# A two-expert routed layer on one core: weights loaded ahead of the routing, copied on chip for four tiles, and matmuls without use in TensorE's waits

## The chip, the cores and the metric

The kernel runs on one core of one Trainium2 chip, as one program. The metric is the device time of one execution in microseconds. Three runs of the kernel before took 91.97, 92.24 and 93.18 us, so the median is 92.24 us. One more execution was profiled; its own time is 92.72 us.

## The reference

`x` is (4, 256, 128): 1024 rows of 128 numbers. The reference first adds to every row a rotated copy of itself. The rotation comes from two unit quaternions (32 of them side by side) and a gate per component, and since the gate is constant along the sequence, the Fourier transform and its inverse cancel. The second layer is a mixture of experts:

```
x = x + rotate(x)                                        # one 128x128 matrix for all rows
gate = rms_norm(x) @ wg_W + wg_b + (cond @ gg_W + gg_b)  # 8 experts
w, i = top_k(softmax(gate), 2)                           # two experts for each row
h1 = relu(x @ W1[e] + b1[e]);  h2 = relu(h1 @ W2[e] + b2[e])   # 128 -> 256 -> 256
out = h2 @ W3[e] + b3[e]                                 # 256 -> 128
x = x + sum over the two experts of w * out
```

## The kernel before, in words

There are 1024 rows with two experts each, so 2048 pairs of row and expert. The kernel sorts the pairs by expert and computes them in 23 tiles of 128 pairs (`NJ` = 16 + 7, since an expert's last tile may be partly filled). Each tile uses one expert's weights, 128 x 1029 floats (514.5 KB) in one buffer of eight, `w[0]` to `w[7]`.

**The opening and the routing** (until about 22 us). SP loads `quats` and the two halves of `x`. TensorE transposes `x` (L547) and multiplies it by the rotation matrix (L556) into three PSUM banks, called `x1`. ScalarE copies these banks to SBUF (L314), VectorE makes the norms, the gates, the two best experts of each row and the number of every row's place in the sorted order. `x1` is stored to DRAM twice (L228), with one of the row's two softmax weights as a 129th column: `x1`, whose rows in SBUF are 136 wide, and `x1_two`, whose rows are 129 wide. So the second store reads one unbroken run in each partition and the first does not. TensorE counts with `chosen_bf` (L568 to L571) and turns one-hot matrices (`is_p`, made by VectorE, GpSimd and ScalarE) into the list of pair numbers, `pair_i` (L581, then L498 on VectorE). Another chain on VectorE ends in `expert_i` (L495), the expert of every tile, and `first_i` (L504), its first pair.

**The gathers.** GpSimd waits until both stores have landed and `pair_i` is there (`x1_stored` 32, `pair_ready`), and then issues 16 indirect DMAs of 128 rows each (L284, `xg`). Meanwhile SP, from `expert_i` on, loads for each tile the weights of its expert straight from DRAM (L236); the first eight at once, later ones when the tile that held the buffer is done (`os_ready`).

**The main loop.** In each step TensorE does the second layer of one tile (L603, 8 passes), the first layer of the next (L611, 4 passes), the third of the one before (L619, 4 passes), and the transpose of one more gathered group (L590); VectorE copies that transpose to `xs` (L508). ScalarE and VectorE apply bias and ReLU, one half each (`h1`: L356 and L518, `h2`: L352 and L514). Finished groups are transposed back (L629), weighted, and scattered by GpSimd (L289). At the end SP reads the two results of each row, VectorE adds them (L531) and SP stores them.

Each engine runs its own list in the order of the program and stops at a wait; SP, ScalarE and GpSimd issue DMAs from their lists.

Of the kernel before, what the change touches and what calls it, by code (L numbers as in the profile page):

```python
# [29 lines left out]
ALU = mybir.AluOpType  # L30
ACT = mybir.ActivationFunctionType
X = mybir.AxisListType.X

P = 128
B, S, H = 4, 256, 128
E, M, TOPK = 8, 256, 2
C, D = 4, H // 4
T = B * S
# [27 lines left out]
NW = 8  # L66


def build(nc, d, out):
# [5 lines left out]
    with ExitStack() as ctx:  # L75
        def sb(name, shape, dt=F32):
            return ctx.enter_context(nc.sbuf_tensor(name, shape, dt))

        def sem(name):
            return ctx.enter_context(nc.semaphore(name))  # L80
# [4 lines left out]
        quats = sb("quats", [2 * C + 1, D + C * QCOLS])  # L85
        w = [sb(f"w{i}", [P, W_COLS]) for i in range(NW)]
# [27 lines left out]
        x1_two = sb("x1_two", [P, NT, H + 1])  # L114
# [68 lines left out]
        small_in, quats_in = sem("small_in"), sem("quats_in")  # L183
        w_in = [sem(f"w_in{i}") for i in range(NW)]
# [27 lines left out]

        def has(tile):
            return 0 <= tile < NJ
# [5 lines left out]
        def _(sp):  # L220
# [4 lines left out]

            sp.wait_ge(weights_ready, 2)
            for k, rows in enumerate((x1, x1_two)):
                sp.dma_start(x1_rows[k * T:(k + 1) * T, :].rearrange("(p t) h -> p t h", t=NT), rows[:, :, 0:H + 1]  # L228
                             ).then_inc(x1_stored, 16)

            sp.wait_ge(expert_ready, 1)
            for j in range(NJ):
                e = sp.value_load(expert_i[0:1, j:j + 1], min_val=0, max_val=E - 1)
                if j >= NW:
                    sp.wait_ge(os_ready, j - NW + 1)
                sp.dma_start(w[j % NW][:, :], d["weights"][bass.ds(e, 1), :, :].rearrange("o p n -> (o p) n")  # L236
                             ).then_inc(w_in[j % NW], 16)
# [55 lines left out]
        def _(act):  # L293
# [18 lines left out]
            def x1_out(i):  # L312
                act.wait_ge(x1_done, i + 1)
                a.activation(x1[:, XB * i:min(XB * i + XB, NT), :], x1_bank(i), ACT.Copy).then_inc(x1_act, 1)  # L314

            x1_out(0)
            x1_out(1)
# [12 lines left out]
            for i in range(len(ps_x1)):  # L330
                ts = slice(XB * i, min(XB * i + XB, NT))
                a.activation(x1_two[:, ts, 0:H], x1_bank(i)[:, :, 0:H], ACT.Copy).then_inc(x1_again, 1)
# [4 lines left out]
            act.wait_ge(slots_ready, 1)  # L337
            act.wait_ge(consts_ready, CONSTS)
# [6 lines left out]

            act.wait_ge(first_ready, 1)
# [23 lines left out]
        def _(dve):  # L370
# [88 lines left out]
            dve.wait_ge(x1_again, len(ps_x1))  # L459
            for k, rows in enumerate((x1, x1_two)):  # L460
                v.tensor_tensor(rows[:, :, H], top_exp[:, :, k], top_sum[:, :], ALU.mult).then_inc(weights_ready, 1)
# [34 lines left out]

            dve.wait_ge(inv_done, 1)
            v.tensor_copy(pair_i[:, :], ps_inv).then_inc(pair_ready, 1)  # L498
# [35 lines left out]
        def _(pe):  # L534
            mm, tr = nc.tensor.matmul, nc.tensor.transpose

            pe.wait_ge(quats_in, 16)
# [3 lines left out]
            ins.then_inc(q_sel, 1)  # L541

# [21 lines left out]
            ins.then_inc(gb_done, 1)  # L564

# [6 lines left out]
            ins.then_inc(rank_done, 1)  # L572

# [9 lines left out]
            ins.then_inc(inv_done, 1)  # L583

# [8 lines left out]
            gathered_rows(0)  # L593
            for s in range(-1, NJ + 2):
# [12 lines left out]
                if has(s + 1):  # L607
                    pe.wait_ge(w_in[(s + 1) % NW], 16 + 16 * ((s + 1) // NW))
                    pe.wait_ge(xs_ready, min(s + 2, NG))
                    for n in range(NC):  # L610
                        mm(pe_l1[n][:, 0:P], w[(s + 1) % NW][:, n * P:(n + 1) * P], xs[:, bass.ds(at, P)],  # L611
                           start=True, stop=True).then_inc(l1_done, 1)
# [77 lines left out]
```

## Time and profile before

| | |
|---|---|
| runs shown, us | 91.97, 92.24, 93.18 |
| profiled execution, us | 92.72 |
| its span, us | 90.7 |
| TensorE busy | 58.6 us (65%) |
| VectorE, ScalarE, GpSimd busy | 44.0, 37.8, 35.4 us |
| first transpose of a gathered group | 27.39 us after the span's start |
| TensorE's last work | about 79.4 us |

The profile covers the span; 2.0 us of the execution lie around it. The main loop is the part in which TensorE is busy without a break; what lies ahead of it is a chain of short steps over all engines, and what lies behind it is DMA and one addition. The column of TensorE's granted clock tells at which of its two levels (1.2 and 2.4 GHz, shown as 0.50 and 1.00) it ran in a stretch.

### The profile page before, as it was taken

What the parts mean: (1) busy time and instruction counts of PE and PEld (TensorE: products, weight loads), DVE (VectorE), ACT (ScalarE), POOL (GpSimd) and SP (SyncE); (2) the same over time, 40 slices, a digit from 0 to 9 for tenths busy, and PEclk for the clock granted to TensorE, in tenths of its full rate; (3) what the DMA queues carried; (4) which work ended last, traced back from release to release, by engine and by line L of the source; (5) the groups of instructions that cost most, each with busy time, mean ns of one, the idle gap of its engine ahead of it and who ended that gap; (6) DMA issues with size and microseconds to landing.
All of it is one profiled execution on the core that took longest, in us unless ns stands there. A gap on an engine that the chain in (4) does not pass through costs nothing.

```text
span 90.7 us, 1789 instructions
## 1 busy us (share of the span) xinstructions
PE 58.6 (65%) x465; PEld 55.5 (61%) x465; DVE 44.0 (49%) x186; ACT 37.8 (42%) x109; POOL 35.4 (39%) x53
## 2 busy tenths in 40 slices
PE   0399602060006699999999999999999999500000
PEld 0389501040004489999999999999999999300000
DVE  2684699997001222455545566664655545310160
ACT  4222981450000131555555756666766767500000
POOL 6300000351877777875000044445554445680000
PEclk9999975555555555999999999999999999975555
DMA  0600000693879999697998888898881210010893
GB/s 20 231 0 0 0 4 0 183 190 93 271 243 307 414 383 392 204 282 243 254 318 309 283 327 289 310 301 272 301 305 63 63 38 29 29 58 29 259 310 125
DMA packets 8059, 17.53 MB, mean 193 GB/s; under 512 B 1266, under 2 KB 4210, under 8 KB 8050
## 3 DMA queue, kind: packets, MB, share of 16 engines
q1 hardware_dynamic: 6882, 15.28, 51.4%
q0 software_dynamic: 1024, 2.11, 7.5%
q8 instruction: 4, 0.07, 0.3%
q10 hardware_dynamic: 144, 0.04, 0.2%
q14 instruction: 5, 0.04, 0.2%
HBM read 14.79 MB, written 2.63 MB: 192 GB/s over the span
## 4 chain that ended last, share of the span: by engine, by line
PE 58%; DMA 23%; DVE 7%; SPq 3%; POOL 2%; issue 2%; ACT 1%; POOLq 0%; ACTq 0%; DVEq 0%
PE bank L603 25%; PE bank L619 12%; PE bank L611 12%; DMA xg<-x_rows,pair_i 7%; DMA x_rows<-x_two 7%; DMA y_sb<-y_rows 4%; PE bank L556 3%; DMA x_sb<-in_x 3%; DMA y_rows<-o_sb,pair_i 2%; PE bank L590 2%; PE bank L547 2%; PE bank L629 2%; SPq L242 1%; DVE top_i L445 1%; POOL xg L284 1%
## 5 line engine op out<-in xcount | busy, mean ns | idle before, releaser
L603 PE MATMUL bank<-h,w 128*128 128x128 f32 x184 | 26.6, 291 | 0.2 <-issue 0.2
L289 POOL DMA_INDIRECT y_rows<-o_sb,pair_i x16 | 15.6, 974 | 23.6 <-DVE o_sb L526 23.3
L603 PEld LDWEIGHTS bank<-h,w 128*128 128x128 f32 x184 | 23.9, 203 | 0.8 <-issue 0.7
L284 POOL DMA_INDIRECT xg<-x_rows,pair_i x16 | 15.4, 960 | 7.5 <-issue 4.6
L611 PE MATMUL bank<-xs,w 128*128 x92 | 15.3, 293 | 0.6 <-DVE xs L508 0.6
L514 DVE TENSOR_SCALAR h<-bank,w 128x128 f32<-128x128 f32 x23 | 8.1, 351 | 15.3 <-PE bank L603 15.3
L619 PE MATMUL bank<-h,w 128*128 128x128 f32 x92 | 14.1, 276 | 0.4 <-ACT os L360 0.4
L611 PEld LDWEIGHTS bank<-xs,w 128*128 128x128 f32 x92 | 13.3, 209 | 0.9 <-issue 0.9
L356 ACT ACTIVATE h<-bank,w 128x128 f32<-128x128 f32 x23 | 8.5, 368 | 11.9 <-PE bank L611 10.8
L352 ACT ACTIVATE h<-bank,w 128x128 f32<-128x128 f32 x23 | 8.5, 368 | 10.4 <-PE bank L603 10.0
L619 PEld LDWEIGHTS bank<-h,w 128*128 128x128 f32 x92 | 12.1, 192 | 0.7 <-ACT os L360 0.7
L360 ACT ACTIVATE os<-bank,w 128x128 f32 x23 | 8.5, 368 | 9.0 <-PE bank L619 9.0
L518 DVE TENSOR_SCALAR h<-bank,w 128x128 f32<-128x128 f32 x23 | 8.1, 351 | 4.3 <-PE bank L611 2.4
L590 PE MATMUL bank<-ident,xg 128*128 128x128 f32 x16 | 4.9, 305 | 8.0 <-DMA xg<-x_rows,pair_i 8.0
L508 DVE COPY xs<-bank 128x128 f32<-128x128 f32 x16 | 4.7, 291 | 9.0 <-PE bank L590 9.0
L278 POOL TENSOR_SCALAR is_p<-iota_col,slot_p 128x128 f16<-128x128 f16 x3 | 2.1, 715 | 14.2 <-DVE slot_p L475 14.2
L590 PEld LDWEIGHTS bank<-ident,xg 128*128 128x128 f32 x16 | 2.5, 154 | 8.3 <-issue 7.5
L526 DVE SCALAR_TENSOR_TENSOR o_sb<-bank,xg,xh 128x128 f32<-128x128 f32 x16 | 5.6, 348 | 3.2 <-PE bank L629 3.2
L531 DVE TENSOR_TENSOR res<-y_sb 128x256 f32<-128x256 f32 (+1 forms) x5 | 1.8, 372 | 6.8 <-DMA y_sb<-y_rows 6.8
L367 ACT ACTIVATE xh<-xg 128x128 f32<-128x128 f32 x16 | 4.8, 300 | 0.0
L629 PE MATMUL bank<-ident,os 128*128 128x128 f32 x16 | 4.4, 274 | 0.5 <-DVE o_sb L526 0.5
L556 PEld LDWEIGHTS bank<-rot,xt_sb 128*128 128x128 f32 x16 | 3.4, 314 | 0.3 <-DVE rot L412 0.3
(109 smaller groups left out, 47.7 us busy)
## 6 DMA issues: line engine op xcount, KB each, us to landing
w<-in_weights SPq DMA_DIRECT2D x23, 514.5 KB, 4.6
y_sb<-y_rows SPq DMA_DIRECT2D x3, 256.0 KB, 3.2
x_rows<-x SPq DMA_DIRECT2D x1, 516.0 KB, 6.1
x_rows<-x_two SPq DMA_DIRECT2D x1, 516.0 KB, 6.1
x_sb<-in_x SPq DMA_DIRECT2D x2, 256.0 KB, 2.7
out<-res SPq DMA_DIRECT2D x3, 128.0 KB, 1.8
xg<-x_rows,pair_i POOLq DMA_INDIRECT x16, 5.2
y_rows<-o_sb,pair_i POOLq DMA_INDIRECT x16, 2.7
```

The lines of the kernel that those rows point to most:

```text
L284: g.indirect_dma_start(xg[n][:, :], None, x1_rows, bass.IndirectOffsetOnAxis(pair_i[:, n:n + 1].bitcast(U32), 0)).then_inc(gathered[n], 16)
L289: g.indirect_dma_start(y_rows, bass.IndirectOffsetOnAxis(pair_i[:, n:n + 1].bitcast(U32), 0), o_sb[n][:, :], None).then_inc(scattered, 16)
L352: a.activation(h2[s % 2][:, 0, :], pe_l2[0][:, 0:P], ACT.Relu, bias=w[s % NW][:, B2_AT:B2_AT + 1]).then_inc(h2_act, 1)
L356: a.activation(h1[:, 0, :], pe_l1[0][:, 0:P], ACT.Relu, bias=w[(s + 1) % NW][:, B1_AT:B1_AT + 1]).then_inc(h1_act, 1)
L360: a.activation(os[:, bass.ds(at, P)], pe_l3[:, 0:P], ACT.Identity, bias=w[(s - 1) % NW][:, B3_AT:B3_AT + 1]).then_inc(os_ready, 1)
L514: v.tensor_scalar(h2[s % 2][:, 1, :], pe_l2[1][:, 0:P], w[s % NW][:, B2_AT + 1:B2_AT + 2], 0.0, ALU.add, ALU.max).then_inc(h2_dve, 1)
L518: v.tensor_scalar(h1[:, 1, :], pe_l1[1][:, 0:P], w[(s + 1) % NW][:, B1_AT + 1:B1_AT + 2], 0.0, ALU.add, ALU.max).then_inc(h1_dve, 1)
L590: tr(pe_xt[:, 0:P], xg[n][:, 0:H], ident[:, :]).then_inc(xt_done, 1)
L603: ins = mm(pe_l2[n][:, 0:P], w[s % NW][:, W2_AT + c * M + n * P:W2_AT + c * M + (n + 1) * P], h1[:, c, :], start=c == 0, stop=c == NC - 1)
L611: mm(pe_l1[n][:, 0:P], w[(s + 1) % NW][:, n * P:(n + 1) * P], xs[:, bass.ds(at, P)], start=True, stop=True).then_inc(l1_done, 1)
L619: ins = mm(pe_l3[:, 0:P], w[(s - 1) % NW][:, W3_AT + c * H:W3_AT + (c + 1) * H], h2[(s - 1) % 2][:, c, :], start=c == 0, stop=c == NC - 1)
L629: tr(pe_o[:, 0:H], os[:, n * P:(n + 1) * P], ident[:, :]).then_inc(ot_done, 1)
```

## The change

- SP loads the weights of all eight experts into `w_all` right behind `x`, at fixed addresses. The loads by `expert_i` remain for tiles 4 to 22, and their first waits until the first gathered group has been transposed (`xt_done`).
- For tiles 0 to 3 (`COPIED`), ScalarE copies the expert's block from `w_all` to `w[0]` to `w[3]`, ahead of the main loop. TensorE waits for `w_copied` there.
- Both copies of `x1` are put into one tile `rows`, 129 wide, by ScalarE from PSUM (six copies, the first of them in front of the second bank's `x1` copy). Each is stored as one run per partition. The second store is issued by ScalarE, after `slots_ready`.
- ScalarE, not VectorE, moves `pair_i` out of PSUM.
- TensorE gets 125 matmuls without use (`keep_clock`, 128 x 128 x 128 in bf16 on a tile of ones, to a bank that is free then), in six places.

```diff
+            for e in range(E):
+                sp.dma_start(w_all[:, e, :], d["weights"][e, :, :]).then_inc(w_all_in, 16)
+
             sp.wait_ge(weights_ready, 2)
-            for k, rows in enumerate((x1, x1_two)):
-                sp.dma_start(x1_rows[k * T:(k + 1) * T, :].rearrange("(p t) h -> p t h", t=NT), rows[:, :, 0:H + 1]
-                             ).then_inc(x1_stored, 16)
+            sp.wait_ge(x1_again, TOPK * len(ps_x1))
+            sp.dma_start(*stored_rows(0)).then_inc(x1_stored, 16)
 
             sp.wait_ge(expert_ready, 1)
-            for j in range(NJ):
+            sp.wait_ge(xt_done, 1)
+            for j in range(COPIED, NJ):
...
+            def row_copy(k, i):
+                ts = slice(XB * i, min(XB * i + XB, NT))
+                a.activation(rows[:, k, ts, 0:H], x1_bank(i)[:, :, 0:H], ACT.Copy).then_inc(x1_again, 1)
+
             x1_out(0)
+            row_copy(0, 0)
             x1_out(1)
...
-            for i in range(len(ps_x1)):
...
+            for k, i in ((0, 1), (0, 2), (1, 0), (1, 1), (1, 2)):
+                row_copy(k, i)
...
             act.wait_ge(slots_ready, 1)
+            act.wait_ge(weights_ready, 2)
+            act.dma_start(*stored_rows(1)).then_inc(x1_stored, 16)
...
+            act.wait_ge(inv_done, 1)
+            a.activation(pair_i[:, :], ps_inv, ACT.Copy).then_inc(pair_ready, 1)
+            act.wait_ge(w_all_in, 16 * E)
+            act.wait_ge(expert_ready, 1)
+            for j in range(COPIED):
+                e = act.value_load(expert_i[0:1, j:j + 1], min_val=0, max_val=E - 1)
+                a.activation(w[j][:, :], w_all[:, bass.ds(e, 1), :].rearrange("p o n -> p (o n)"), ACT.Copy).then_inc(w_copied, 1)
             act.wait_ge(first_ready, 1)
...
+            def keep_clock(times):
+                for _ in range(times):
+                    mm(bank[3][:, 0:P], ones_bf[:, :], ones_bf[:, :], start=True, stop=True)
+
+            pe.wait_ge(const_step, 2)
+            keep_clock(10)
             pe.wait_ge(quats_in, 16)
...
             ins.then_inc(q_sel, 1)
+            keep_clock(12)
...
             ins.then_inc(gb_done, 1)
+            keep_clock(38)
...
             ins.then_inc(rank_done, 1)
+            keep_clock(25)
...
             ins.then_inc(inv_done, 1)
+            keep_clock(36)
...
             gathered_rows(0)
+            keep_clock(4)
```

ScalarE's list at the end of the routing, before (the last row is the first tile's `h1`):

```order
L332 ACTIVATE x_two<-bank 128x3x128 x2
L332 ACTIVATE x_two<-bank 128x2x128
L335 ACTIVATE top_exp<-top_exp 128x64
L340 ACTIVATE dist<-iota_col,slot_p 128x128 x5
L344 ACTIVATE is_p<-dist 128x640
L356 ACTIVATE h<-bank,w 128x128
```

The same place in the changed kernel, from the last three row copies to the first weight copy (an ISA row is a step on registers):

```order
L328 ACTIVATE rows<-bank 128x3x128 x2
L328 ACTIVATE rows<-bank 128x2x128
L349 ACTIVATE top_exp<-top_exp 128x64
L353 DMA x_rows<-rows 128x1032
L357 ACTIVATE dist<-iota_col,slot_p 128x128 x5
L361 ACTIVATE is_p<-dist 128x640
L364 ACTIVATE pair_i<-bank 128x16
L368 TENSOR_LOAD expert_i
L368 ISA x2
L369 ISA
L369 ACTIVATE w<-w_all 128x1029
```

A DMA now stands ahead of ScalarE's one-hots, and `pair_i` and four weight copies (one is shown) ahead of the first `h1`.

TensorE's list from its start to the counting of the routing, in the changed kernel; the L560 rows are `keep_clock`, and without them the list is that of before:

```order
L560 MATMUL bank<-ones_bf 128x128 x10
L566 MATMUL bank<-quats 32x21 x4
L560 MATMUL bank<-ones_bf 128x128 x12
L575 MATMUL bank<-ident,x_sb 128x128 x8
L584 MATMUL bank<-rot,xt_sb 128x136 x8
L591 MATMUL bank<-small,cond 128x8 x4
L560 MATMUL bank<-ones_bf 128x128 x38
L597 MATMUL bank<-chosen_bf,ones_bf 128x64
```

Of the L560 rows only the first waits, for the tile of ones; the others start as soon as the row above them is done, and the row below them starts behind them.

SP's list around the stores of `x1`, before (1024x1x129 are 1024 runs of 129 floats):

```order
L224 DMA x_sb<-in_x 128x512 x2
L228 DMA x_rows<-x 1024x1x129
L228 DMA x_rows<-x_two 128x1032
L233 TENSOR_LOAD expert_i
L233 ISA x2
L236 ISA
L236 DMA w<-in_weights 128x1029
```

And in the changed kernel:

```order
L231 DMA x_sb<-in_x 128x512 x2
L234 DMA w_all<-in_weights 128x1029 x8
L238 DMA x_rows<-rows 128x1032
L243 TENSOR_LOAD expert_i
L243 ISA x2
L246 ISA
L246 DMA w<-in_weights 128x1029
```

Eight loads come ahead of the one store that is left here, and that store now has the shape that only the second had.

## Rows read from the trace of the kernel before

**Rows 1.** The page's 40 slices: the granted clock of TensorE, in tenths.

```profile
PEclk9999975555555555999999999999999999975555
```

**Rows 2.** The chain that ended last: start us, us, what.

```profile
16.04 6.07 DMA x_rows<-x_two
...
22.39 1.18 POOL xg L284
...
39.08 0.90 PE bank L603 x8
```

**Rows 3.** Timeline, opening: start us, us, engine, line, operation; idle time before it.

```profile
2.40 0.31 PE L539 MATMUL bank<-quats 9*32 9x21 f32 x8 [2.40 <-DMA quats<-in_quats]
...
4.05 1.94 PE L547 MATMUL bank<-ident,x_sb 128*128 128x128 f32 x8 [1.34 <-DMA x_sb<-in_x]
...
5.91 3.59 PE L556 MATMUL bank<-rot,xt_sb 128*128 128x136 f32 x16
...
9.01 0.51 ACT L314 ACTIVATE x<-bank 128x408 f32<-128x408 f32 x1 [0.85 <-PE bank L556]
...
9.43 1.05 PE L563 MATMUL bank<-small,cond 34*128 34x8 f32 x8
```

**Rows 4.** Windows around the two changes of the granted clock: PE, PEld, DVE, ACT, POOL, clock, DMA.

```profile
12.25:12.50 0.25, 0.00 (x0) 0.00 (x0) 0.25 (x5) 0.25 (x1) 0.00 (x0) 0.79 0.00 0
...
36.25:36.50 0.25, 0.25 (x4) 0.25 (x4) 0.11 (x1) 0.07 (x1) 0.11 (x1) 0.93 1.01 379
```

**Rows 5.** Timeline, the routing on ScalarE, TensorE, VectorE and SP's queue.

```profile
12.15 1.10 ACT L332 ACTIVATE x_two<-bank 128x384 f32<-128x384 f32 x3
...
14.20 0.26 ACT L335 ACTIVATE top_exp<-top_exp 128x64 f32<-128x64 f32 x1 [0.95 <-DVE top_exp L447]
...
14.76 0.24 PE L568 MATMUL bank<-chosen_bf,ones_bf 128*128 128x64 bf16 x1 [4.27 <-DVE chosen_bf L454]
...
14.86 0.40 PE L571 MATMUL bank<-chosen_bf,ones_bf 128*128 128x56 bf16 x7
...
15.38 0.62 SPq L228 DMA_DIRECT2D x_rows<-x  x1
...
17.16 1.57 ACT L340 ACTIVATE dist<-iota_col,slot_p 128x128 f16<-128x128 f16 x5 [2.70 <-DVE slot_p L475]
...
18.26 1.69 PE L581 MATMUL bank<-fields,is_p 128*128 128x16 f16 x16 [3.00 <-DVE is_p L484]
18.76 0.74 ACT L344 ACTIVATE is_p<-dist 128x640 f16<-128x640 f16 x1
...
20.74 0.17 DVE L495 TENSOR_SCALAR expert_i<-expert_f 1x23 int32<-1x23 f32 x1
20.83 0.15 DVE L498 CAST pair_i<-bank 128x16 int32<-128x16 f32 x1
```

**Rows 6.** Windows over the two stores of x1, last column GB/s.

```profile
16.50:19.20 2.70, 0.89 (x6) 0.59 (x6) 2.56 (x15) 2.01 (x6) 1.89 (x3) 0.50 1.10 234
19.20:21.50 2.30, 0.70 (x11) 0.42 (x11) 2.06 (x12) 0.30 (x1) 0.23 (x1) 0.50 0.81 185
```

**Rows 7.** Window over the first tiles, DMA share and GB/s last.

```profile
30.18:36.30 6.12, 5.89 (x25) 5.33 (x26) 1.49 (x5) 1.10 (x3) 4.68 (x5) 0.50 1.03 395
```

**Rows 8.** Timeline of SP's queue: the first eight weight loads.

```profile
21.88 8.01 SPq L236 DMA_DIRECT2D w<-in_weights  x8
```

**Rows 9.** The gathers xg by tile: us from issue to landing, of 16.

```profile
DMA to landing us min/median/max: 3.1/5.2/6.4
```

**Rows 10.** Timeline, TensorE: transposes of groups 0 and 3, tile 1's second layer.

```profile
27.39 0.45 PE L590 MATMUL bank<-ident,xg 128*128 128x128 f32 x1 [7.44 <-DMA xg<-x_rows,pair_i]
...
33.92 2.04 PE L603 MATMUL bank<-h,w 128*128 128x128 f32 x8
...
36.91 0.27 PE L590 MATMUL bank<-ident,xg 128*128 128x128 f32 x1
```

**Rows 11.** The page's DMA issues: weight loads, KB each, median us to landing.

```profile
w<-in_weights SPq DMA_DIRECT2D x23, 514.5 KB, 4.6
```

More of the change, by code:

```diff
@@ L66 @@
 NW = 8
+COPIED = 4
 def build(nc, d, out):
@@ L85, in build @@
         quats = sb("quats", [2 * C + 1, D + C * QCOLS])
+        w_all = sb("w_all", [P, E, W_COLS])
         w = [sb(f"w{i}", [P, W_COLS]) for i in range(NW)]
@@ L113, in build @@
         x1 = sb("x1", [P, NT, H + E])
-        x1_two = sb("x1_two", [P, NT, H + 1])
+        rows = sb("rows", [P, TOPK, NT, H + 1])
         sq = sb("sq", [P, NT, H])
@@ L183, in build @@
         small_in, quats_in = sem("small_in"), sem("quats_in")
+        w_all_in, w_copied = sem("w_all_in"), sem("w_copied")
         w_in = [sem(f"w_in{i}") for i in range(NW)]
@@ L210, in build, with stored_rows @@
         block = ctx.enter_context(nc.Block())
+        def stored_rows(k):
+            return (x1_rows[k * T:(k + 1) * T, :].rearrange("(p t) h -> p (t h)", t=NT),
+                    rows[:, k, :, :].rearrange("p t h -> p (t h)"))
         def has(tile):
@@ L329, in _ @@
             a.activation(act_warm[:, :], cond[D:D + 1, 0, 0:1], ACT.Exp)
-            for i in range(len(ps_x1)):
-                ts = slice(XB * i, min(XB * i + XB, NT))
-                a.activation(x1_two[:, ts, 0:H], x1_bank(i)[:, :, 0:H], ACT.Copy).then_inc(x1_again, 1)
+            for k, i in ((0, 1), (0, 2), (1, 0), (1, 1), (1, 2)):
+                row_copy(k, i)
             act.wait_ge(top_ready, 1)
@@ L458, in _ @@
             link(v.reciprocal(top_sum[:, :], top_sum[:, :]))
-            dve.wait_ge(x1_again, len(ps_x1))
-            for k, rows in enumerate((x1, x1_two)):
-                v.tensor_tensor(rows[:, :, H], top_exp[:, :, k], top_sum[:, :], ALU.mult).then_inc(weights_ready, 1)
+            for k in range(TOPK):
+                v.tensor_tensor(rows[:, k, :, H], top_exp[:, :, k], top_sum[:, :], ALU.mult).then_inc(weights_ready, 1)
             dve.wait_ge(rank_done, 1)
@@ L495, in _ @@
             v.tensor_scalar(expert_i[:, :], expert_f[:, :], float(E - 1), None, ALU.min).then_inc(expert_ready, 1)
-            dve.wait_ge(inv_done, 1)
-            v.tensor_copy(pair_i[:, :], ps_inv).then_inc(pair_ready, 1)
             link(v.scalar_tensor_tensor(unused[:, :], ntile[:, :], float(P), count[0:1, :], ALU.mult, ALU.subtract))
@@ L607, in _ @@
                 if has(s + 1):
-                    pe.wait_ge(w_in[(s + 1) % NW], 16 + 16 * ((s + 1) // NW))
+                    if s + 1 < COPIED:
+                        pe.wait_ge(w_copied, s + 2)
+                    else:
+                        pe.wait_ge(w_in[(s + 1) % NW], 16 * len(range(s + 1, COPIED - 1, -NW)))
                     pe.wait_ge(xs_ready, min(s + 2, NG))
```

## The prediction, made before the changed kernel ran

> **What bounds the kernel now.** I read the chain of waits first, to see which transfer or engine ends each stretch, then the timeline of the opening and of the routing, and last the windows, for clock and DMA rate.
>
> In the chain the second store of `x1` takes 6.07 us, from 16.04 to 22.11; only 0.28 us later does GpSimd issue the first gather, at 22.39 [rows 2]. The pair numbers were there at 20.83 + 0.15 = 20.98 [rows 5], so the stores hold the gathers, by 1.1 us. TensorE then stands until 27.39 [rows 10]: 5.0 us from issue to use, since the first gather shares the DMA engines with eight weight loads that SP issues from 21.88 on [rows 8]. From there to the transpose of group 3 at 36.91 it runs at half clock; the clock comes back within the window 36.25 to 36.50 [rows 4]. One step of eight passes takes 2.04 us at 33.92 [rows 10] and 0.90 us later [rows 2]. From 36.91 on the loop is TensorE's own, and the change puts nothing into it; the end behind it is not touched either. So all that can be won lies before 36.91.
>
> One number must not be read off the page. The slices show full clock from the start [rows 1], but L556 took 3.59 us for 16 passes of 136 columns, 0.224 us each [rows 3]; at full clock a pass of 128 columns takes 0.90 / 8 = 0.112 us [rows 2]. So the opening ran at half clock, whatever the slices show. The Trainium skill ("TensorE: Matmul & The Clock Gate", Part 1) says that throttled is the default and that activity releases it. That agrees with the durations and speaks against the slices; by the slices the opening could gain nothing, by the rule up to the 1.4 us below.
>
> **The change, part by part.** Everything is summed against the profiled 92.72 us, which is 0.5 us above the median of the runs, 92.24.
>
> *Fillers in the opening.* TensorE is kept at work from before 2.40 instead of from 4.05 [rows 3]. The second `x1` bank is ready just ahead of 9.01 [rows 3]; a pass behind a rise of the clock takes half as long. If the clock rose before L556, that bank's 12 passes would save 12 x 0.112 = 1.35; if it doesn't rise ahead of 9.0, nothing. The nearest row is the loop's: there TensorE worked from 30.2 on, with 5.89 of 6.12 us busy [rows 7], before the clock rose [rows 4]. From a start at 1.2 to 2.7 that would be late in L556, so I take a value nearer to the low end: -0.5, and the whole routing with it; ends 0 and -1.4.
>
> *Row copies.* The one put ahead of the second bank's copy costs 384 columns at 1.10 us per 1024 [rows 5], 0.41 us, in 0.85 us of idle time [rows 3]: nothing. The later ones grow from 1024 to 1664 columns, +0.69 us, ahead of `top_exp`, where ScalarE has 0.95 us to spare [rows 5]: nothing, with 0.26 us left. If that cover goes, VectorE waits for `exp_ready` and the routing is late by the excess.
>
> *Eight loads in the opening.* 8 x 514.5 KB = 4.2 MB behind `x`, whose first half is used at 4.05 [rows 3]. At 395 GB/s [rows 7] that is 10.7 us, so they end near 15; the first store stands behind them in SP's queue and is due at 15.38 [rows 5]. That just fits; at 234 GB/s [rows 6] it doesn't (a rival below).
>
> *Stores and gather start.* Contiguous runs alone bring nothing: the first, broken store ran at 234 GB/s, and the second, which was unbroken already, at 185 [rows 6]. New is that the second goes out on ScalarE's queue behind `slots_ready`, at 17.16 [rows 5], instead of 16.04, but no longer behind the first. Its issue (0.62, the row of the first store [rows 5]) puts ScalarE's one-hots from 18.76 + 0.74 = 19.50 to 20.1; five short matmuls and the move of `pair_i` on ScalarE (VectorE's took 0.15 [rows 5]) end near 20.8, no longer behind `expert_i`. The landing lies between 20.8, where `pair_i` would decide, and 22.11 as before. No row is nearer to one end; taken is the middle, 21.4, and the first gather at 21.7 instead of 22.39: -0.7; ends 0 and -1.3.
>
> *Landing of the first gather.* With no weight load in flight (SP now waits for `xt_done`) I take the shortest of the 16, 3.1 us [rows 9], plus 0.2 as a margin, since the first issue alone takes 1.18 us [rows 2]: 3.3 instead of 5.0, so -1.7; ends 0 (as before) and -1.9. Group 0 is transposed at 21.7 + 3.3 = 25.0, before the shift of 0.5.
>
> *First tiles.* Up to group 3's transpose TensorE does 32 passes and three transposes, 28 of the passes at half clock. At full clock these save 28 x 0.112 = 3.1 us, the transposes 3 x (0.45 - 0.27) = 0.5 [rows 10]; together -3.6, so 9.5 becomes 5.9. Ends 0 and -3.9 (with the stall on group 1 gone). What is late next: ScalarE's four copies, about 1.1 us each by the 1024 columns [rows 5]. The first starts at 20.91 + 1.0, the time SP took from `expert_i` to its first load [rows 5, 8]. If register loads run beside the copies, they end at 26.3, which is just when the first `h1` is due (25.0 + 1.3 for a transpose, VectorE's copy of it and four passes with their handovers, an estimate from the durations above): nothing. If they alternate, at some 1.9 us each, they end at 29.5 and cost 3.2. I take the first. Tile 4's weights, issued about 26.3, land near 31 [rows 11], 2 us ahead of need. Group 3's gather starts 25.7 and is due at 30.9; the median landing is 5.2 [rows 9]: no cost, at most 1.2.
>
> *Fillers later.* They cost nothing while they end before the next work comes: 38 from 10.48 to 14.76 (0.113 us each), 25 from 15.26 to 18.26 (0.120), 12 from 2.71 to 4.05 (0.112) [rows 3, 5], 36 from 20.6 to 25.0 (0.122). No row shows a bf16 matmul of 128 columns. Below it lie L571's, 0.40 / 7 = 0.057 us with 8 to 56 columns [rows 5]; above it L556's passes, 0.224, with float operands [rows 3]. I take half of the latter for half the bytes, 0.11 at half clock and 0.055 at full: they fit. The same page of the Trainium skill states 107 and 56 ns for such matmuls in a row; by these the sum stays as it is.
>
> *`pair_i` off VectorE* frees 0.15 us ahead of `first_i`, which has 3 us of slack: 0.
>
> **Sum:** 0.5 + 0.7 + 1.7 + 3.6 = 6.5, so 92.72 - 6.5 = 86.2; with all terms at their good ends 92.72 - 8.5 = 84.2.
>
> **Rivals.**
>
> 1. *The clock does not hold.* Before, it fell in 12.25 to 12.50, some 1.9 us behind TensorE's last work at 10.48 [rows 3, 4]. With fillers the pauses are about 2 us (12.6 to 14.8), 1.6 us and, behind 16 short matmuls that VectorE paces (18.26 to 19.95), another 2 us: near enough to fall once more. For holding: each burst is dense and comes in every pause. If it fell near 20, the 36 fillers and the first tiles bring it back part of the way through: about half of the 3.6 is lost, 88.0; all of it, 89.8.
> 2. *Loads block the first store.* At 234 GB/s they end at 22 and the store, behind them in the same queue, lands 3 us later: first gather 3.7 us later than forecast, 89.9. Against it: 395 GB/s with small gathers in between [rows 7].
> 3. *Copies alternate with register loads:* +3.2, 89.4.
> 4. *Slower: the fillers outlast the waits.* Decided by their price: above 0.112 us at half clock each run ends behind the work it stands ahead of. At 0.224, 12 cost 1.3, 38 cost 4.2, 25 cost 2.6 less what the one-hots still hide (1.5 taken), 36 cost 3.7: 10.7 us, and 96.9 in all; the sign changes at about 0.18. For it: no row shows the price. Against: L571 stands at 0.057 with the same stationary tile.
>
> **Chances and numbers.** Forecast (clock holds) 0.55, rival 1 0.26, rivals 2 and 3 0.05 each, rival 4 0.04; 0.05 for other delays. The likeliest gives 86.2 us. The range is 84.2, the good ends, to 89.0, which takes in rival 1 up to three quarters of its loss and leaves out its rest and rivals 2 to 4, under 0.2. A change within 2% can't be told from none here; 2% below the median is 90.4. Forecast and rivals 1 to 3 lie below it: faster 0.89; the others in parts: same 0.07, slower 0.04.
>
> **What would show it.** In the changed profile: L584 below 3.5 us and the second bank's copy before 9.0 (opening); the first gather issued near 21.2 and released by a store; group 0 transposed near 24.5, group 3 near 30.4; eight passes of the first tiles near 0.9 us and a granted clock of 1.00 from then on; no L560 row still running when `x_in`, `chosen_ready` or the first gather comes. Wrong: passes of 2 us there (rival 1), stores that start only when loads end (2), ScalarE's copies nearly 2 us apart with TensorE waiting for `h1` (3), L560 rows of 0.2 us (4).

## The result, and the profile of the changed kernel

| | before | changed |
|---|---|---|
| runs, us | 91.97, 92.07, 92.24, 93.18 | 87.26, 87.69, 88.34, 88.62 |
| median, us | 92.16 | 88.02 |
| profiled execution, its span, us | 92.72, 90.7 | 88.34, 86.3 |
| TensorE busy | 58.6 us (65%) | 66.8 us (77%) |

The changed kernel takes 0.953 of the time of before, interval 0.948 to 0.957, so it is faster by 4.3 to 5.2%. (Here and below a ratio leaves out executions that lie more than 1.5% above the fastest of their kernel, the profiled ones of `hold`, `after_again`, `no_gate` and `hold_gate2` among them, and is missing where only one execution is left; a median takes all.) The forecast was 86.2 us, with a range of 84.2 to 89.0.

Cut at the marks that the prediction used, the two profiled executions differ like this. Each mark is the start of a row, and the six stretches add up to the span.

| stretch, us | before | changed | difference | predicted |
|---|---|---|---|---|
| to the first counting matmul (L568, now L597) | 14.76 | 14.08 | -0.68 | -0.5 |
| to the first gather's issue | 7.63 | 6.65 | -0.98 | -0.7 |
| to the transpose of group 0 | 5.00 | 2.88 | -2.12 | -1.7 |
| to the transpose of group 3 | 9.52 | 8.31 | **-1.21** | **-3.6** |
| to the last transpose of a finished group | 42.23 | 42.17 | -0.06 | 0 |
| to the end of the span | 11.56 | 12.21 | +0.65 | 0 |
| sum | 90.70 | 86.30 | -4.40 | -6.5 |

One term is off by far: the first tiles. The profile shows why in one line. This is the page's row of the granted clock in 40 slices, of the changed kernel:

```profile
PEclk9999997599965579999999999999999999955555
```

Before, the clock was low in the 6th slice and from there to the first tiles [rows 1, 4]. Now it falls in the 7th slice, comes back, and falls **again** in slices 12 to 15, which is where the first tiles are. Windows of the same kernel place three of its edges (columns as in [rows 4]):

```profile
14.00:14.25 0.25, 0.17 (x4) 0.18 (x5) 0.22 (x3) 0.00 (x0) 0.00 (x0) 0.68 0.94 379
24.25:24.50 0.25, 0.00 (x0) 0.00 (x0) 0.00 (x0) 0.25 (x1) 0.16 (x1) 0.66 0.01 0
31.00:31.25 0.25, 0.25 (x4) 0.25 (x4) 0.12 (x1) 0.07 (x1) 0.25 (x1) 0.68 1.02 412
```

A mean of 0.66 or 0.68 is a window in which the clock stood partly at 1.00 (2.4 GHz) and partly at 0.50 (1.2 GHz). The timeline of TensorE tells what it did before each edge (columns as in [rows 3]; rows in between are left out, here and below):

```profile
9.58 2.30 PE L560 MATMUL bank<-ones_bf 128*128 128x128 bf16 x38
14.08 0.23 PE L597 MATMUL bank<-chosen_bf,ones_bf 128*128 128x64 bf16 x1 [2.20 <-DVE chosen_bf L478]
14.43 2.83 PE L560 MATMUL bank<-ones_bf 128*128 128x128 bf16 x25
19.39 2.17 PE L560 MATMUL bank<-ones_bf 128*128 128x128 bf16 x36
23.61 0.30 PE L621 MATMUL bank<-ident,xg 128*128 128x128 f32 x1 [2.05 <-DMA xg<-x_rows,pair_i]
29.05 2.04 PE L635 MATMUL bank<-h,w 128*128 128x128 f32 x8
31.92 0.27 PE L621 MATMUL bank<-ident,xg 128*128 128x128 f32 x1
```

The 38 fillers were done by 11.88, and TensorE stood for 2.20 us; the clock fell within 0.2 us of its next work. The 36 ran at full clock, 0.060 us each, and were done by 21.56; TensorE stood for 2.05 us, transposed group 0 in 0.30 us, and the clock was gone at 24.25 to 24.50. So the first tiles began at half clock, and eight passes at 29.05 still took 2.04 us, as in [rows 10], until the clock came back between 31.0 and 31.25.

The start of the gathers came as far forward as was hoped, and more:

```profile
8.32 0.52 ACT L324 ACTIVATE x<-bank 128x408 f32<-128x408 f32 x1
13.52 0.26 ACT L349 ACTIVATE top_exp<-top_exp 128x64 f32<-128x64 f32 x1 [0.33 <-DVE top_exp L471]
19.57 0.18 ACT L364 ACTIVATE pair_i<-bank 128x16 int32<-128x16 f32 x1 [0.38 <-PE bank L611]
20.73 1.18 POOL L294 DMA_INDIRECT xg<-x_rows,pair_i  x1 [1.98 <-DMA x_rows<-rows]
21.16 3.91 ACT L369 ACTIVATE w<-w_all 128x1029 f32 x4 [1.41 <-DVE expert_i L518]
```

The second bank of `x1` is copied at 8.32, before at 9.01 [rows 3]. The row copies left ScalarE 0.33 us of idle time ahead of `top_exp`. The four weight copies took 3.91 us together, one behind the other without gaps. The DMA part of the page (KB each, median us to landing) shows the new transfers:

```profile
w_all<-in_weights SPq DMA_DIRECT2D x8, 514.5 KB, 8.5
x_rows<-rows SPq DMA_DIRECT2D x1, 516.0 KB, 4.3
x_rows<-rows ACTq DMA_DIRECT2D x1, 516.0 KB, 4.0
```

Both stores of `x1` landed in 4.0 to 4.3 us, where the second took 6.07 [rows 2].

### The profile page after: what moved, and what is told of

Same layout as the page of the kernel before. It is cut to its first block, busy times and chain, and to the rows that moved or that the text cites. A ratio compares the mean times of both kernels' runs of the same rounds, so it can differ in the third digit from the quotient of the medians.

```text
span 86.3 us, 2048 instructions
## 1 busy us (share of the span) xinstructions
PE 66.8 (77%) x590; PEld 63.3 (73%) x590; DVE 43.7 (51%) x185; ACT 42.9 (50%) x117; POOL 35.3 (41%) x53
## 3 DMA queue, kind: packets, MB, share of 16 engines
q0 software_dynamic: 1024, 2.11, 7.9%
## 4 chain that ended last, share of the span: by engine, by line
PE 64%; DMA 15%; DVE 9%; issue 3%; ACT 2%; SPq 2%; POOL 2%; POOLq 0%; ACTq 0%; DVEq 0%
PE bank L635 26%; PE bank L646 13%; PE bank L654 12%; DMA y_sb<-y_rows 5%; DMA x_rows<-rows 5%; DMA xg<-x_rows,pair_i 3%; PE bank L560 3%; DMA y_rows<-o_sb,pair_i 3%; PE bank L621 3%; PE bank L575 2%; PE bank L664 2%; PE bank L584 2%; SPq L252 2%; DVE top_i L469 1%; POOL y_rows L299 1%
## 5 line engine op out<-in xcount | busy, mean ns | idle before, releaser
L560 PE MATMUL bank<-ones_bf 128*128 128x128 bf16 x125 | 10.4, 254 | 1.2 <-POOL ones_bf L264 1.2
L560 PEld LDWEIGHTS bank<-ones_bf 128*128 128x128 bf16 x125 | 9.2, 116 | 1.3 <-POOL ones_bf L264 1.2
```

The costliest lines, as they stand in the source:

```text
L560: mm(bank[3][:, 0:P], ones_bf[:, :], ones_bf[:, :], start=True, stop=True)
```

## The experiments

The theory behind the miss: the fillers do not hold the clock over the waits, and that is what the first tiles lack. Its rival: something else in the first tiles (landings, the weight copies) holds them back, and a held clock gains nothing there. Around it stood questions on the stores, the loads ahead and the wait for `xt_done`. "First tiles" below is the time from the transpose of group 0 to that of group 3, from the profiled execution. "Before" in a batch is the kernel before, run on the same chip.

### Longer runs of fillers

```diff
-            keep_clock(38)
+            keep_clock(72)
-            keep_clock(25)
+            keep_clock(45)
-            keep_clock(36)
+            keep_clock(70)
```

> The changed kernel with longer bursts in three places: 72 for 38, 45 for 25, 70 for 36. Theory (pauses): the clock fell at 24.3 us because TensorE stood from 21.56 to 23.61 ahead of the first gathered group; with the pauses filled it holds, the 28 slow passes of the first tiles take half as long, group 3 is transposed 5.0 to 5.9 us behind group 0 instead of 8.3, and the kernel takes 85.0 to 85.8 us. Rival (overrun): the longer bursts end behind the waits, since at half clock 45 matmuls at 0.113 us take 5.1 us where 3.1 are free; group 0 comes 1 to 2 us later and the time stays at 88 or rises to 89.

Median 87.17 us (85.73 to 88.28, 4 runs; before 92.43). The timeline:

```profile
18.94 5.70 PE L560 MATMUL bank<-ones_bf 128*128 128x128 bf16 x70
24.48 0.28 PE L621 MATMUL bank<-ident,xg 128*128 128x128 f32 x1
30.12 0.27 PE L621 MATMUL bank<-ident,xg 128*128 128x128 f32 x1
```

The first tiles took 30.12 - 24.48 = 5.64 us instead of 8.31, so the theory holds where it was made, and the rival at the head of this section falls. But the clock fell at 20.1, behind the 16 short one-hot matmuls, and came back at 23.6; the 70 fillers therefore took 5.70 us and ended at 24.64, some 0.6 us too late for group 0. It is rival 4's mechanism in small, caused by the clock and not by the price of a filler. The median lies between the two times that were expected.

### Fillers between the one-hot matmuls too

```diff
+                if kt < DVE_ONEHOTS:
+                    keep_clock(2)
+                elif kt == ACT_ONEHOT - 1:
+                    keep_clock(6)
```

with 70, 42 and 68 in the three long runs.

> The changed kernel with bursts of 70, 42 and 68 in place of 38, 25 and 36, and with two such matmuls behind each of the eight one-hot matmuls that VectorE paces and six ahead of the last five. Theory (the stretch of short one-hot matmuls is where the clock is lost): the clock stays at its upper level from the opening on, group 3 comes 5.5 to 6 us behind group 0, and the kernel takes 85.0 to 86.2 us. Rival: the clock falls all the same, the long bursts run at half clock and end behind the first gather: 87 to 88.5 us.

Median 87.14 us (85.7 to 87.97, 6 runs; before 92.31), ratio 0.936, interval 0.927 to 0.945. First the page's row of the clock, then TensorE's timeline:

```profile
PEclk9999999999999999999999999999999999975555
```

```profile
19.03 3.96 PE L560 MATMUL bank<-ones_bf 128*128 128x128 bf16 x68
23.16 0.30 PE L625 MATMUL bank<-ident,xg 128*128 128x128 f32 x1 [0.17 <-DMA xg<-x_rows,pair_i]
29.04 0.27 PE L625 MATMUL bank<-ident,xg 128*128 128x128 f32 x1
30.94 0.27 PE L625 MATMUL bank<-ident,xg 128*128 128x128 f32 x1
```

With the clock held throughout, the first tiles took 29.04 - 23.16 = 5.88 us; the prediction had 5.9. So the size of the term was right and its condition wasn't met. The whole kernel did not follow, though: its median lies in the range of the rival, and the changed kernel, run again in the same batch (below), has nearly the same, 87.18 us and a ratio of 0.937. Part of the gain came back at once: from group 3 to the last transpose this kernel took 43.20 us, the changed one 42.17. The chain of waits shows where:

```profile
31.21 0.41 issue
31.62 1.13 PE bank L639 x8
33.75 0.17 issue
33.92 1.13 PE bank L639 x8
36.05 0.90 PE bank L639 x8
```

TensorE stops for 0.41 and 0.17 us, and two blocks of eight passes take 1.13 us instead of 0.90. Together that is 1.04 us, the whole difference. The profile names no releaser for the two stops. They lie right behind the transposes of groups 4 and 5, at 30.94 and 33.48, whose gathers were issued at 25.50 and 26.75 and took 5.3 and 6.3 us to land, so they came at about 30.80 and 33.05. It looks as if the tiles had caught up with the gathers; `half_w` and `hold_gate2` below bear on it.

### No fillers at all

All six `keep_clock` calls are taken out of the changed kernel; run in two batches.

> The changed kernel without any matmul without use. Theory: the fillers brought 0.7 us in the opening (L584 back to 3.6 us) and about 1 us in the first tiles; without them 89.3 to 90.0 us, group 3 about 9.1 us behind group 0. Rival (the fillers bring the routing part only, since the clock had fallen by the first tiles anyway): 88.6 to 88.9 us, and group 3 still 8.3 us behind group 0.

> The changed kernel without the matmuls without use, with more rounds than before. Theory (eaten gain): what the fillers win in the opening ends in the wait for the stores, which stand behind the eight loads, and in the first tiles the clock has fallen again by the time they start; so the time is within 0.5 us of the changed kernel's. Rival: the fillers are worth 1 us or more, and the earlier run of this kernel was a lucky draw; 89 us or more.

Medians 87.42 (86.87 to 88.73, 4 runs; before 92.43) and 88.09 us (87.45 to 88.58, 8 runs; before 92.31); ratios 0.944 (0.937 to 0.950) and 0.956 (0.952 to 0.960). The changed kernel gave 0.953 and, run again with the second batch, 0.937 (below). In that batch the intervals lie apart, in favour of the fillers, and the medians by 0.9 us (88.09 against 87.18, single times 87.45 to 88.58 against 85.84 to 88.44). But the two batches of one and the same kernel lie almost as far apart, so **whether the fillers as they stand pay on the changed kernel is not settled by these runs.** None of the expected ranges was met: the first batch came out below both, the second, 0.9 us above the changed kernel of its batch, between the two. From the second profile:

```profile
20.91 1.18 POOL L294 DMA_INDIRECT xg<-x_rows,pair_i  x1 [1.91 <-ACT pair_i L364]
23.84 0.45 PE L616 MATMUL bank<-ident,xg 128*128 128x128 f32 x1 [4.04 <-DMA xg<-x_rows,pair_i]
31.10 0.27 PE L616 MATMUL bank<-ident,xg 128*128 128x128 f32 x1
```

Without fillers the first tiles took 7.26 us (7.24 in the other batch), less than with them (8.31). Here the clock had been low since 11.5, and it came up at 28.5, during the tiles' own work. With fillers it was up at 17.5, fell just as the tiles began, and was back only behind 31.0.

### The changed kernel again

> The changed kernel once more, beside the three that follow, on the same chip. 87.5 to 88.5 us; the single times spread over more than 1 us, since the granted clock comes and goes at other places of the opening in each execution. All theories expect the same; it is the base of the next three.

Median 87.18 us (85.84 to 88.44, 6 runs; before 92.31), ratio 0.937, interval 0.930 to 0.944. In this profile the clock fell at 19.7 and came back at 29.9; the first tiles took 7.91 us. TensorE had stood for 2.20 us ahead of L597 here too, and the clock had not fallen behind that. The same program ran from 85.84 to 88.62 us over both batches, and in its two profiles the edges of the clock lie elsewhere. In this batch the three executions with a mean granted clock of 0.906 to 0.917 took 85.84 to 86.85 us, the three with 0.875 to 0.879 took 87.50 to 88.44: the shorter ones lie where the forecast's 86.2 is. The clock isn't the only cause, since `hold_onehots`, at 0.913 to 0.949, spread as far (85.70 to 87.97). This spread of 3% hides differences of less than 1%.

### The fillers alone, on the kernel before

The five places ahead of the gathers and the one behind group 0's transpose, 125 fillers, and nothing else of the change.

> The kernel before with the 125 matmuls without use in the same six places, and nothing else of the change. Theory: 0.7 us from the opening, and little in the first tiles, since the 36 end near 22 and the first group comes near 26.7: 91.0 to 91.7 us. Rival (the fillers carry most of the gain by themselves): 88.5 to 89.5 us.

Median 91.03 us (90.11 to 92.56, 4 runs; before 92.43), ratio 0.981, interval 0.973 to 0.989.

```profile
21.21 1.17 POOL L284 DMA_INDIRECT xg<-x_rows,pair_i  x1 [3.20 <-DMA x_rows<-x_two]
26.02 0.45 PE L601 MATMUL bank<-ident,xg 128*128 128x128 f32 x1 [4.48 <-DMA xg<-x_rows,pair_i]
34.64 0.27 PE L601 MATMUL bank<-ident,xg 128*128 128x128 f32 x1
```

The gather is issued 1.18 us earlier than in [rows 2], by the opening alone: L597's counterpart starts at 13.37 here. The landing (4.81 us, before 5.00) and its releaser, the second store, are as before. Group 0 is transposed in 0.45 us, so the clock had gone by then. The time is within what was expected, 91.0 to 91.7: on the kernel before, the fillers alone bring 1.1 to 2.7%.

### Loads and copies out: weights by `expert_i`, as before

```diff
-            for e in range(E):
-                sp.dma_start(w_all[:, e, :], d["weights"][e, :, :]).then_inc(w_all_in, 16)
...
-            for j in range(COPIED, NJ):
+            for j in range(NJ):
+                if j == COPIED:
+                    sp.wait_ge(xt_done, 1)
```

ScalarE's copies are out as well; the loads of tiles 0 to 3 start at `expert_ready`.

> The changed kernel without the loads ahead of the routing and without ScalarE's copies: SP loads the weights of tiles 0 to 3 by expert as soon as the experts are known, the others behind the first gathered group as in the changed kernel. Theory: the first gather then shares the DMA engines with four loads and lands 1 to 2 us later than the 2.88 us of the changed kernel: 89.0 to 90.0 us. Rival (not the loads, but only their number in flight or the stores' queue decides): the first group within 0.4 us of the changed kernel's 23.6, 88.0 us.

Median 88.88 us (87.9 to 90.05, 4 runs; before 92.43), ratio 0.958, interval 0.950 to 0.966. The DMA rows of the page, then the timeline:

```profile
x_rows<-rows SPq DMA_DIRECT2D x1, 516.0 KB, 2.7
x_rows<-rows ACTq DMA_DIRECT2D x1, 516.0 KB, 2.7
```

```profile
18.83 0.18 ACT L362 ACTIVATE pair_i<-bank 128x16 int32<-128x16 f32 x1 [0.39 <-PE bank L604]
19.90 1.17 POOL L292 DMA_INDIRECT xg<-x_rows,pair_i  x1 [1.90 <-ACT pair_i L362]
23.94 0.30 PE L614 MATMUL bank<-ident,xg 128*128 128x128 f32 x1 [1.56 <-DMA xg<-x_rows,pair_i]
```

Two readings. With no loads beside them, stores of unbroken runs land in 2.7 us, where both took 6.1 before. And the gather no longer waits for a store but for `pair_i`: it is issued at 19.90, 0.89 us behind that copy's end at 19.01. The landing is 4.04 us with four loads in flight and 2.88 with none, so the loads ahead buy about 1.2 us there. In the changed kernel they cost the stores 1.3 to 1.6 us each. The stores' time goes with the end of those loads, not with their number: all eight are there in the two profiles without fillers too; with their last packets moved by 17.1 us the stores took 4.0 and 3.5, by 16.0 us 2.8 and 2.7 (17.4 in the changed kernel). What the loads ahead and the copies gain in the kernel's time can't be told: the median is 0.1 us under the expected 89.0 to 90.0, but the interval overlaps that of the changed kernel (0.948 to 0.957).

### Both stores on ScalarE, ahead of its wait for the slots

```diff
-            sp.dma_start(*stored_rows(0)).then_inc(x1_stored, 16)
...
-            act.wait_ge(slots_ready, 1)
             act.wait_ge(weights_ready, 2)
-            act.dma_start(*stored_rows(1)).then_inc(x1_stored, 16)
+            act.wait_ge(x1_again, TOPK * len(ps_x1))
+            for k in range(TOPK):
+                act.dma_start(*stored_rows(k)).then_inc(x1_stored, 16)
+            act.wait_ge(slots_ready, 1)
```

> The changed kernel, but ScalarE issues both stores of x1 as soon as the softmax weights are written (it stands idle there), on its own queue and not behind the eight loads on SP's. Theory (rival 2 of the prediction in part: the loads delay the stores by about 0.8 us, and ScalarE's issue delays the one-hots by 0.3): the stores land by 19.5 us, the first gather is released by pair_i near 19.6 instead of 20.7, group 0 is transposed near 22.5, and the kernel takes 86.6 to 87.2 us. Rival (the DMA engines are full of the loads whichever queue the stores use): stores land at 20.3 as before, 87.7 to 88.3 us.

Median 87.87 us (86.62 to 89.36, 6 runs; before 92.31), ratio 0.948, interval 0.940 to 0.956: as the changed kernel, and as the rival had it.

```profile
x_rows<-rows ACTq DMA_DIRECT2D x2, 516.0 KB, 4.8
```

```profile
20.58 1.18 POOL L290 DMA_INDIRECT xg<-x_rows,pair_i  x1 [2.42 <-DMA x_rows<-rows]
```

The second store goes out at about 14.5 (the two issues take 0.87 us from 14.15 on) instead of 16.47, on a queue without weight loads, and the two land in 4.8 us (median). So it isn't its place in SP's queue that slows a store but the loads that move at the same time. The Trainium skill ("DMA: Bandwidth & Descriptors", Rules for kernel authors) says that spreading DMAs over the issuing engines does not raise bandwidth, since all share 16 DMA engines; this run agrees, 4.8 us against 4.0 and 4.3.

### Four loads ahead instead of eight

```diff
-            for e in range(E):
+            for e in range(COPIED):
                 sp.dma_start(w_all[:, e, :], d["weights"][e, :, :]).then_inc(w_all_in, 16)
```

Experts 4 to 7 are not loaded ahead, so the copies are right only for inputs whose first four tiles use experts 0 to 3.

> The changed kernel with only experts 0 to 3 loaded ahead of the routing (enough for the first four tiles of these inputs, since the pairs are sorted by expert; it would not do for every input). Theory (the eight loads hold up the stores): the loads end near 10 us instead of 17, the stores land by 19 us instead of 20.4, the first gather is released by pair_i near 19.8, group 0 is transposed near 22.6, and the time is 0.7 to 1.0 us below the changed kernel's, 86.4 to 87.2 us. Rival (the stores take their time for another reason): gather and time as in the changed kernel, 87.2 to 88.0 us.

Median 87.42 us (86.78 to 88.88, 6 runs; before 92.9), ratio 0.952, interval 0.944 to 0.959.

```profile
21.50 1.17 POOL L294 DMA_INDIRECT xg<-x_rows,pair_i  x1 [1.90 <-ACT pair_i L364]
24.41 0.30 PE L621 MATMUL bank<-ident,xg 128*128 128x128 f32 x1 [0.74 <-DMA xg<-x_rows,pair_i]
34.39 0.33 PE L621 MATMUL bank<-ident,xg 128*128 128x128 f32 x1
35.14 1.13 PE L635 MATMUL bank<-h,w 128*128 128x128 f32 x8 [0.42 <-issue]
```

Stores land in 2.7 us again and the releaser turned to `pair_i`, as in the theory, but the time is the rival's. In the changed kernel `pair_i` ended at 19.75; with 0.88 us behind it the gather could not have started before 20.63, and it started at 20.73. The two limits lie within 0.1 us, which is why faster stores bring nothing to the gather's start: from L597 to it there are 6.54 us here, 6.65 in the changed kernel.

The rest of this profile is another matter. The opening ran longer (L584 took 3.54 us, and L597 came 0.88 us later), but the clock, which had fallen at 16.1, came up at 22.9 under the 36 fillers and stayed up, with 0.74 us of standing ahead of group 0. So the first tiles took 5.89 us with the fillers of the changed kernel, and the loop 43.16. In that loop the transpose of group 5 at 34.39 comes 0.05 us behind the landing of its gather (issued at 27.98, 6.36 us), 0.3 us late, and a stop of 0.42 us follows.

### No wait for `xt_done` ahead of the loads of tile 4

```diff
             sp.wait_ge(expert_ready, 1)
-            sp.wait_ge(xt_done, 1)
```

> The changed kernel without SP's wait for the first transpose: the loads of tiles 4 to 7 go out as soon as the experts are known. Theory: their packets then meet the first gathers, gather 0 lands in 3.5 to 4.5 us instead of 2.9, and the time is 0.5 to 1.5 us above the changed kernel's, 88.0 to 89.0 us. Rival (the first weight load starts so late that gather 0 is through): within 0.3 us of the changed kernel's, 87.2 to 88.0 us.

Median 89.52 us (87.93 to 92.14, 6 runs; before 92.9), ratio 0.968, interval 0.953 to 0.983.

```profile
21.53 1.18 POOL L293 DMA_INDIRECT xg<-x_rows,pair_i  x1 [3.57 <-DMA x_rows<-rows]
26.17 0.44 PE L620 MATMUL bank<-ident,xg 128*128 128x128 f32 x1 [3.92 <-DMA xg<-x_rows,pair_i]
```

The landing is 4.64 us instead of 2.88, so the wait is worth 1.8 us of it; before it was 5.00. The loads now start at 20.40, while the second store is on its way (5.6 us), and the gather is released by a store again. Landing and median both lie a little above what was expected (3.5 to 4.5 us, 88.0 to 89.0 us).

### Clock held, wait one group later

`hold_onehots` with `sp.wait_ge(xt_done, 2)`, so that two groups land ahead of the loads.

> The kernel hold_onehots, with SP's loads of tile 4 and on held back until the second transpose instead of the first. In hold_onehots the loop took 43.2 us from group 3 to the last transpose, and 42.2 in the others, with two breaks ahead of the second layers behind groups 4 and 5. Theory (with the clock up, TensorE catches up with the gathers, which the weight loads slow down): fewer loads in flight, breaks gone, loop 42.2 to 42.6 us, 85.0 to 86.4 us. Rival (the breaks have another cause, the fetch of TensorE's longer list of instructions for one): breaks remain, 86.4 to 87.5 us.

Median 87.06 us (85.66 to 87.67, 8 runs; before 92.9), ratio 0.938, interval 0.929 to 0.948. The clock stood at 1.00 from 10 to 70, last columns but two:

```profile
10.00:70.00 60.00, 57.49 (x620) 55.76 (x620) 35.05 (x146) 36.99 (x101) 29.11 (x31) 1.00 0.73 259
```

The first tiles took 5.96 us and the loop 42.75, between 42.17 and 43.20: one stop of 0.29 us is left, behind group 6 instead of 4 and 5. The time is that of the rival, and no gain over the wait at the first group can be told.

The four profiles in which the first tiles ran at full clock (`hold`, `hold_onehots`, `half_w` and this one) have five such stops. Each is behind a transpose whose gather had landed at most 0.4 us before it, and the next eight passes start some 0.8 us behind that landing; from group 3 to group 10 no gather that landed 0.6 us or more ahead is followed by one. So the stops follow the landings: the tiles caught up with the gathers. The rival cause named above, TensorE's longer list, falls, since `half_w` has the list of the changed kernel. What fills the 0.8 us, no run shows.

### Four loads and the longer fillers

`half_w` and the fillers of `hold_onehots`, 52 in the last run.

> Both together: experts 0 to 3 alone ahead of the routing, and the bursts of hold_onehots with 52 instead of 68 in the last place, since the first group is due a microsecond earlier. Theory: the two gains add, group 0 near 22.6, group 3 some 5.9 us behind it, 84.3 to 85.6 us. Rival (they don't add: an earlier start meets later gathers): 86 us or more.

Median 86.47 us (86.13 to 87.84, 6 runs; before 92.9), ratio 0.944, interval 0.938 to 0.950; the same reservation on the inputs.

```profile
19.01 0.18 ACT L364 ACTIVATE pair_i<-bank 128x16 int32<-128x16 f32 x1 [0.53 <-PE bank L611]
20.07 1.17 POOL L294 DMA_INDIRECT xg<-x_rows,pair_i  x1 [2.04 <-ACT pair_i L364]
23.01 0.30 PE L625 MATMUL bank<-ident,xg 128*128 128x128 f32 x1 [1.13 <-DMA xg<-x_rows,pair_i]
30.20 0.27 PE L625 MATMUL bank<-ident,xg 128*128 128x128 f32 x1
```

It is the lowest median, but above the 84.3 to 85.6 of the theory. After 52 fillers TensorE stood for 1.13 us ahead of group 0 and for 0.56 us shortly behind it, and in this profile the clock fell at 25.2 and came back at 28.6, so the first tiles took 7.19 us. By its ratio it isn't apart from the kernels with a held clock.

## Why the prediction came out as it did

The time lies within the range and on the side that was forecast. The likeliest case, 86.2 us, did not come: what came was rival 1 at its priced half, 88.0, against a measured 88.02. That so close a hit is partly luck: of the 3.6 us of the first tiles 2.4 were lost, not half, and the tail took 0.65 us more; the opening, the gather's start and the landing gave 0.9 us more than forecast.

- **The step that failed: the first tiles, -3.6, "clock holds" at 0.55.** Measured -1.21. It rested on "each burst is dense and comes in every pause". The bursts were short of the pauses: 2.20 us were left ahead of L597 and 2.05 us ahead of group 0, and in this profile the clock fell behind both. Rival 1 had named these pauses, with almost these lengths, and should have been the likelier case: in all seven profiles with the fillers of the change the clock fell between 14.0 and 19.75, and in six of them the first tiles ran at half clock in part. Rival 1 put the fall near 20, where `after_again` has it; in this profile the fall that cost the time came at 24.3, although the clock had been up since 17.5. The length of a pause alone doesn't decide: `after_again` kept the clock behind the same 2.20 us. The size of the term stands: with the clock up, 5.64 to 5.96 us in four profiles against 5.9.
- **What the term did not see:** with the clock up in the first tiles the loop became 0.5 to 1.0 us longer, 42.70 to 43.20 in those four profiles against 42.17. The prediction had asked only for group 3's gather ("no cost, at most 1.2"). It is those of groups 4 to 6 that come late. So the whole 3.6 could not have been kept.
- **Opening, -0.5:** mechanism right, size near. It measured -0.68, with L584 taking 2.75 us, now partly at full clock. Over the eleven profiles of kernels with fillers in the opening, that block took 2.09 to 3.54 us (seven of them at most 2.2) and L597 or its counterpart started between 13.32 and 14.96; the two without had 3.02 and 3.17, and 14.26 and 14.32. The mean of the eleven is 13.8, so against the two without fillers the gain is the 0.5 that was taken; the other 0.5 to the 14.76 of before is not the fillers' and stays unexplained, with one profile of before. The moment of the rise differs from execution to execution. The slices show 1.00 there again, although this block ran partly at half clock. The Trainium skill ("TensorE: Matmul & The Clock Gate", Part 1) has the throttled state as the default; the 2.75 us, between 3.59 and 2.09, agree.
- **Row copies, 0:** right, 0.33 us left where 0.26 was worked out.
- **Eight loads, "end near 15":** mis-sized. Seven had moved by 14.5, as worked out, but the eighth's last packets only at 17.4, beside both stores. Rival 2 did not come, since the first store was not held back: it shared the DMA engines and landed at 14.70 + 4.3 = 19.0.
- **"Contiguous runs alone bring nothing": not borne out.** The argument was that the second, unbroken store of before was no faster [rows 6]. With both unbroken and no loads beside them each lands in 2.7 us; on the kernel before, with fillers, they took 6.2 and 6.3. Of the 3.4 us between, the changed kernel got 1.8 to 2.1. What slowed the unbroken store of before is open. It stood behind the broken one on the same queue, but it was also written otherwise, as eight rows per partition (`(p t) h -> p t h`, now `p (t h)`): its issue took 0.66 us, now 0.33, and in 19.2 to 21.5, with no packet of the broken store's size left, it still moved at 185 GB/s [rows 6], where in `late_w` such a store alone moves at 352 (14.75 to 16.25). No run separates place and form. The term of -0.7 came out at -0.98, but not by the middle between two bounds: the stores were faster, and `pair_i` was next.
- **The bound by `pair_i`:** it was set at `pair_i`'s end, with 0.28 us to the issue as behind a store. Measured behind `pair_i` are 0.88 to 0.89 us where it is the releaser (four kernels). On the other side ScalarE's store issue took 0.34 us, not the 0.62 of a store of broken runs, and `pair_i` came earlier for it. The two nearly cancel.
- **Landing, -1.7:** measured -2.12, better than the good end of -1.9. The wait for `xt_done` and the loads ahead do it: 4.64 us without the first, 4.04 without the second, 2.88 with both.
- **Price of a filler:** 0.060 us at full clock and 0.113 at half (2.30 / 38, 2.83 / 25), taken 0.055 and 0.11. Rival 4 falls. **Copies beside register loads:** four in 3.91 us. Rival 3 falls.
- **Tail, 0:** +0.65 us. All profiles of the other kernels show 11.96 to 13.21 here, the fillers alone 12.31, and the one profile of before 11.56. The change has nothing in that stretch, so I put it to the spread of single executions; with one profile of before that is argued, not shown.

What stays open: whether the fillers pay in the median of the changed kernel; why a held clock, worth about 2 us in the first tiles less 1 us in the loop, does not show in the medians of its batch; what the unbroken store of before waited for; and why one program's clock falls at other places in other executions.

## What to carry to other kernels

Work without use is of little worth if it ends well before the wait does: here bursts that ended 1 to 2 us early did not keep the clock up for the real work in most profiles, so count what is left of the wait, not the burst, and look at more than one execution. A stage that gets faster meets the next limit: here the tiles caught up with the gathers. When an unbroken transfer looks as slow as a broken one, see what stands ahead of it on its queue, and how its access is written, before you conclude that runs don't matter. And before taking one of two waits off a gate, measure the other with its own handover: here two limits lay 0.1 us apart, and two edits that eased one of them moved nothing.

## What the runs showed of the hardware that was not expected

- A store of 516 KB in unbroken runs lands in 2.7 us alone (`late_w`, `half_w`, `half_hold`), in 3.5 to 5.6 beside weight loads, and, written as rows and behind a store of broken runs on the same queue, in 6.1 to 6.3 (before and `fill_only`). Its issue takes 0.33 us written as one run, 0.66 written as rows; that of the broken one 0.62 [rows 5].
- A gather that waits for a ScalarE copy is issued 0.88 to 0.89 us behind that copy's end (`late_w`, `half_w`, `half_hold` and `no_fill_again`), one that waits for a store 0.29 us behind its landing (20.44 to 20.73).
- The clock fell not only behind pauses: in `hold` TensorE's pauses in the routing were 0.30 us ahead of L597 and 0.55 ahead of the 16 short one-hot matmuls, which are paced by other engines and took 1.96 us, and it went at 20.1, within the fillers that followed. With two fillers behind each of the first eight and six ahead of the last five it stayed up (`hold_onehots`, `hold_gate2`).
